# Sums of graph messages by destination: the carry as one more row of the product, and the product in two single-pass halves

## What was changed

The products of a tile get a 126th row in front of the 125 edges (TC = T + 1). Row 0 has the last destination of the tile before as its key; its values are the total of that destination, copied from row 0 of the last product in PSUM (row 0 of the match matrix's output sums what belongs to the tile's own last key, since `dkey` has that key in place 0). The match matrix is 0/1 in fp32r, one comparison in place of two; the weights move to the gathered rows, which ScalarE and VectorE split into two fp32r parts, `gh` and `gl`. One product of each part replaces the two in fp32. The carried row is split in the same way, by one ScalarE and one VectorE instruction of 1 x 512. `total`, `key_now` and their copies are gone. `res` has four buffers in place of two, and each store goes in two parts, of 112 and 13 rows. In the stage before, GpSimd prepares the new columns (five transfers in place of two, and some more small instructions; cut to four lines here).

```diff
-        dfield = whole.enter_context(nc.sbuf_tensor("dfield", [T, ET, 4], F32))
-        dprev = whole.enter_context(nc.sbuf_tensor("dprev", [T, ET + 1], F32))
-        dnext = whole.enter_context(nc.sbuf_tensor("dnext", [T, ET], F32))
-        dplace = whole.enter_context(nc.sbuf_tensor("dplace", [T, 3, ET], I32))
+        TC = T + 1
+        dcol = whole.enter_context(nc.sbuf_tensor("dcol", [TC, ET, 4], F32))
+        dkey = whole.enter_context(nc.sbuf_tensor("dkey", [TC, ET], F32))
+        dnext = whole.enter_context(nc.sbuf_tensor("dnext", [TC, ET], F32))
+        dplace = whole.enter_context(nc.sbuf_tensor("dplace", [TC, 3, ET], I32))
...
+                last_keys = by_dst[0:E, 0:1].rearrange("(t p) f -> p (t f)", p=T)[T - 1:T, :]
+                pool.dma_start(dkey[1:TC, :], by_dst[0:E, 0:1].rearrange("(t p) f -> p (t f)", p=T)).then_inc(a_field, 16)
+                pool.dma_start(dkey[0:1, :], last_keys).then_inc(a_field, 16)
+                pool.dma_start(dcol[0:1, 1:ET, 0:1].rearrange("p t f -> p (t f)"), last_keys[:, 0:ET - 1]).then_inc(a_field, 16)
...
-            stores = 32 if first else 16
+            stores = MOVED * (2 if first else 1)
             NG, NSUM = 6, 3
             with ExitStack() as ph:
                 sb, ps = holder(ph)
-                g = [sb(f"{nm}_g{b}", [T, D]) for b in range(NG)]
-                key_now = [sb(f"{nm}_key_now{b}", [T, 1]) for b in range(2)]
-                match = [sb(f"{nm}_match{b}", [T, 2, T]) for b in range(4)]
-                total = [sb(f"{nm}_total{b}", [T, D]) for b in range(2)]
-                res = [sb(f"{nm}_res{b}", [T, D]) for b in range(2)]
+                g = [sb(f"{nm}_g{b}", [TC, D]) for b in range(NG)]
+                gh, gl = ([sb(f"{nm}_{n}{b}", [TC, D], F32R) for b in range(2)] for n in ("gh", "gl"))
+                match = [sb(f"{nm}_match{b}", [TC, TC], F32R) for b in range(4)]
+                res = [sb(f"{nm}_res{b}", [TC, D]) for b in range(4)]
...
                 @block.sync
                 def _(sp):
                     def step(a):
-                        b = a.buf()
+                        b = a.buf(4)
                         sp.wait_ge(s_res, a.t + 1)
-                        sp.dma_start(neigh[bass.ds(a.t * T, T), c0:c0 + D], res[b][:, :]).then_inc(s_out[b], 16)
-                        if first:
-                            sp.dma_start(neigh1[bass.ds(a.t * T, T), :], res[b][:, :]).then_inc(s_out[b], 16)
+                        for rows in PARTS:
+                            below = slice(rows.start + 1, rows.stop + 1)
+                            sp.dma_start(neigh[bass.ds(a.t * T, T), c0:c0 + D][rows, :], res[b][below, :]).then_inc(s_out[b], 16)
+                            if first:
+                                sp.dma_start(neigh1[bass.ds(a.t * T, T), :][rows, :], res[b][below, :]).then_inc(s_out[b], 16)
                     tiles(sp, step, ET, UN)
-                    for b in range(2):
-                        sp.wait_ge(s_out[b], stores * (ET // 2))
+                    for b in range(4):
+                        sp.wait_ge(s_out[b], stores * (ET // 4))
 
...
-                        if not a.early(NG):
-                            pool.wait_ge(s_sum, a.t - NG + 1)
+                        if a.early(NG):
+                            pool.wait_ge(s_zero, a.t + 1)
+                        else:
+                            pool.wait_ge(s_gl, a.t - NG + 1)
...
                 @block.scalar
                 def _(act):
-                    def now(a):
+                    def split(a):
+                        b = a.buf()
+                        act.wait_ge(s_g[a.buf(NG)], 16 * a.use(NG) + 16)
                         if not a.early(2):
-                            act.wait_ge(s_key, a.t - 1)
-                        nc.scalar.copy(key_now[a.buf()][:, :], dfield[:, bass.ds(a.t, 1), 0:1].rearrange("p o f -> p (o f)")).then_inc(s_now, 1)
-
-                    def keep_total(a):
-                        b, b4 = a.buf(), a.buf(NSUM)
+                            act.wait_ge(s_sum, a.t - 1)
+                        nc.scalar.activation(gh[b][:, :], g[a.buf(NG)][:, :], ACT.Copy, scale=dcol[:, a.t, 1:2]).then_inc(s_gh, 1)
+
+                    def carry(a):
+                        b = a.later(1).buf()
                         act.wait_ge(s_sum, a.t + 1)
-                        nc.scalar.activation(total[b][:, :], sum_ps[b4][0:T, :], ACT.Copy).then_inc(s_tot, 1)
+                        act.wait_ge(s_gl, a.t + 2)
+                        nc.scalar.activation(gh[b][0:1, :], sum_ps[a.buf(NSUM)][0:1, :], ACT.Copy).then_inc(s_carry, 1)
 
                     def step(a):
-                        at(keep_total, a)
-                        at(now, a.later(4))
+                        at(split, a.later(1))
+                        if 0 <= a.c < ET - 1:
+                            carry(a)
                         if a.c >= 0:
                             for k in share(k0, k1, a.c, ET):
                                 nodes_scalar(act, k)
-                    tiles(act, step, ET, UN, before=4)
+                    for b in range(NG):
+                        nc.scalar.activation(g[b][0:1, :], neigh_b[0:1, 0:D], ACT.Copy, scale=0.0).then_inc(s_zero, 1)
+                    tiles(act, step, ET, UN, before=1)
 
                 @block.vector
                 def _(dve):
-                    nc.vector.memset(total[1][:, :], 0.0).then_inc(s_zero, 1)
-
                     def prepare(a):
                         b4 = a.buf(4)
                         dve.wait_ge(s_key, a.t + 1)
                         if not a.early(4):
                             dve.wait_ge(s_sum, a.t - 3)
 
-                        nc.vector.tensor_scalar(match[b4][:, 0, :], keys_rows,
-                                                dfield[:, bass.ds(a.t, 1), 0:1].rearrange("p o f -> p (o f)"),
-                                                dfield[:, bass.ds(a.t, 1), 1:2].rearrange("p o f -> p (o f)"), ALU.is_equal, ALU.mult)
-                        nc.vector.tensor_scalar(match[b4][:, 1, :], keys_rows,
-                                                dprev[:, bass.ds(a.t, 1)], None, ALU.is_equal).then_inc(s_m, 1)
+                        nc.vector.tensor_scalar(match[b4][:, :], keys_rows, dcol[:, a.t, 0:1], None, ALU.is_equal).then_inc(s_m, 1)
+
+                    def split_low(a):
+                        b = a.buf()
+                        dve.wait_ge(s_gh, a.t + 1)
+                        nc.vector.scalar_tensor_tensor(gl[b][:, :], g[a.buf(NG)][:, :], dcol[:, a.t, 1:2], gh[b][:, :].bitcast(F32),
+                                                       ALU.mult, ALU.subtract).then_inc(s_gl, 1)
+
+                    def carry_low(a):
+                        b = a.later(1).buf()
+                        dve.wait_ge(s_carry, a.t + 1)
+                        nc.vector.tensor_tensor(gl[b][0:1, :], sum_ps[a.buf(NSUM)][0:1, :], gh[b][0:1, :].bitcast(F32), ALU.subtract)\
+                            .then_inc(s_clow, 1)
 
                     def add_bias(a):
-                        b = a.buf()
-                        dve.wait_ge(s_tot, a.t + 1)
-                        if not a.early(2):
-                            dve.wait_ge(s_out[b], stores * a.use())
-                        nc.vector.scalar_tensor_tensor(res[b][:, :], sum_ps[a.buf(NSUM)][0:T, :], 1.0 if first else 1.0 / 3.0,
-                                                       neigh_b[0:T, c0:c0 + D], ALU.mult, ALU.add).then_inc(s_res, 1)
+                        b = a.buf(4)
+                        dve.wait_ge(s_sum, a.t + 1)
+                        if not a.early(4):
+                            dve.wait_ge(s_out[b], stores * a.use(4))
+                        nc.vector.scalar_tensor_tensor(res[b][:, :], sum_ps[a.buf(NSUM)][0:TC, :], 1.0 if first else 1.0 / 3.0,
+                                                       neigh_b[0:TC, c0:c0 + D], ALU.mult, ALU.add).then_inc(s_res, 1)
 
                     def step(a):
                         at(prepare, a.later(3))
+                        at(split_low, a.later(1))
+                        if 0 <= a.c < ET - 1:
+                            carry_low(a)
                         at(add_bias, a)
                         if a.c >= 0:
                             for k in share(k0, k1, a.c, ET):
...
                     def keys(a):
                         if not a.early(1):
                             pe.wait_ge(s_m, a.t)
-                        pe.wait_ge(s_now, a.t + 1)
-                        nc.tensor.transpose(keys_rows, key_now[a.buf()][:, :].to_broadcast([T, T]), ident[0:T, 0:T]).then_inc(s_key, 1)
-
-                    def own_sums(a):
-                        b4, b, n = a.buf(4), a.buf(NSUM), a.use(NG)
+                        nc.tensor.transpose(keys_rows, dkey[:, a.t:a.t + 1].to_broadcast([TC, TC]), ident[0:TC, 0:TC]).then_inc(s_key, 1)
+
+                    def sums_of(a):
+                        b = a.buf(NSUM)
```

(71 more changed lines are left out.)

## The computation

```python
def _graph_conv(x, W0, W1, b, diag, edge_vals, edge_src, edge_dst):
    self_term = diag[:, None] * (x @ W0)
    msgs = edge_vals[:, None] * (x @ W1)[edge_src]
    neigh = jax.ops.segment_sum(msgs, edge_dst, num_segments=n)
    return jax.nn.relu(self_term + neigh + b)
...
h = _graph_conv(x, W0_1, W1_1, b1, diag, edge_vals, edge_src, edge_dst)
h = _graph_conv(h, W0_2, W1_2, b2, diag, edge_vals, edge_src, edge_dst)
return (h + x) * 0.5
```

## Baseline

| | |
|---|---|
| median of 3 runs | 1403.19 us |
| profiled execution, its own time | 1400.53 us |
| span of its trace | 1398.6 us |
| TensorE (PE) busy | 1164.7 us, 83% |
| VectorE (DVE) busy | 853.0 us, 61% |
| GpSimd (POOL) busy | 858.2 us, 61% |
| ScalarE (ACT) busy | 591.3 us, 42% |
| granted TensorE clock, mean | 0.921 of full speed |
| products of the first sum | from 633.0 to about 790 us |
| products of the second sum | from about 943 to 1088.8 us |

### One profiled run, no edit

The page is one execution under the profiler, slowest core; times in us unless marked ns, Lnnn a source line. Parts: engine busy times, 40 slices in busy tenths (PEclk is TensorE's granted clock), DMA queues, the critical chain, the costliest instruction groups (busy, mean ns, idle before and its releaser), DMA issues. The chain is left out here.

```text
span 1398.6 us, 17311 instructions
## 1 busy us (share of the span) xinstructions
PE 1164.7 (83%) x5207; PEld 887.9 (63%) x5207; DVE 853.0 (61%) x2037; ACT 591.3 (42%) x1013; POOL 858.2 (61%) x830
## 2 busy tenths in 40 slices
PE   3488888946588899976999958895999799989996
PEld 1366666734476678852677746773767588777774
DVE  2555555628678776522677725452777577767675
ACT  2335555613134444421444424431444465555563
POOL 7066666528477466548666557774665487777762
PEclk8699999977589999996999979997999899999998
DMA  9133333241133433335444412222444224444431
GB/s 205 54 78 89 91 90 91 67 122 53 45 83 78 75 89 99 102 89 177 152 142 141 121 53 75 74 79 84 139 132 126 72 86 120 137 138 136 130 105 57
DMA packets 92569, 142.49 MB, mean 102 GB/s; under 512 B 45243, under 2 KB 45533, under 8 KB 92227
## 3 DMA queue, kind: packets, MB, share of 16 engines
q0 software_dynamic: 59296, 88.52, 23.6%
q1 hardware_dynamic: 31817, 50.36, 12.0%
q10 hardware_dynamic: 1364, 2.50, 0.8%
HBM read 101.15 MB, written 61.82 MB: 117 GB/s over the span
## 5 line engine op out<-in xcount | busy, mean ns | idle before, releaser
L1584 POOL DMA_INDIRECT out<-n_s,node_of x79 | 80.6, 1020 | 151.7 <-ACT n_s L1644 90.1
L186 PE MATMUL n_mm<-w_dense_hi,n_hi 128*128 128x512 f32 (+1 forms) x316 | 136.9, 433 | 10.3 <-PEq L156 9.1
L186 PE MATMUL n_mm<-w_slot_hi,n_hi 128*128 128x512 f32 (+1 forms) x316 | 131.8, 417 | 3.8 <-DVE n_s L1720 3.7
L186 PE MATMUL n_mm<-w_dense_lo,n_hi 128*128 128x512 f32 (+1 forms) x316 | 125.7, 398 | 0.0
L186 PE MATMUL n_mm<-w_slot_hi,n_lo 128*128 128x512 f32 (+1 forms) x316 | 125.4, 397 | 0.0
L186 PE MATMUL n_mm<-w_dense_hi,n_lo 128*128 128x512 f32 (+1 forms) x316 | 125.4, 397 | 0.0
L186 PE MATMUL n_mm<-w_slot_lo,n_hi 128*128 128x512 f32 (+1 forms) x316 | 125.1, 396 | 0.0
L1568 POOL TENSOR_TENSOR n_xs<-n_xs,half_c 128x512 f32<-128x512 f32 (+1 forms) x79 | 102.9, 1302 | 1.8
L328 ACT ACTIVATE waste<-key_row,key_col 125x2500 bf16<-125x2500 f32 x40 | 94.7, 2368 | 5.7 <-PEq L156 5.7
L1550 POOL DMA_INDIRECT n_xs<-in_x,node_of x79 | 79.6, 1008 | 25.4 <-issue 25.4
L1536 POOL DMA_INDIRECT node_fields<-table,node_of x79 | 79.3, 1004 | 23.8 <-issue 23.7
(11 more groups left out here) (314 smaller groups left out, 3446.7 us busy)
## 6 DMA issues: line engine op xcount, KB each, us to landing
neigh<-c_res SPq DMA_DIRECT2D x60, 250.0 KB
vrow<-by_src SPq DMA_DIRECT2D x20, 224.0 KB
xrow<-x_by_src SPq DMA_DIRECT2D x20, 224.0 KB
x_new<-u SPq DMA_DIRECT2D x20, 224.0 KB
z_rows<-z SPq DMA_DIRECT2D x20, 224.0 KB
z_rows<-h_z SPq DMA_DIRECT2D x20, 224.0 KB
m_all<-in_L_gnn_W SPq DMA_DIRECT2D x3, 1024.0 KB, 10.7
later_w<-in_L_gnn_W POOLq DMA_DIRECT2D x4, 512.0 KB, 4.8
```

The lines of the kernel that those rows point to most:

```text
L186: last = nc.tensor.matmul(bank[0:m, :], a[:, k, 0:m], b[:, k, :], start=(n == 0), stop=(n == 3 * KC - 1))
L1584: self.pool.indirect_dma_start(out, bass.IndirectOffsetOnAxis(ap=node_of[0:m, c:c + 1], axis=0), s2[c % NS][0:m, :], None, bounds_check=se ...
```

## Measured

The kernel now needs 3.5% more time.

The change made the kernel slower: 1450.93 us (median of 4 runs, 1447.77 to 1453.79) against 1400.72 us before (median of 4), a ratio of 1.0352 with a 95% interval of 1.0303 to 1.0400. The forecast was 1370 us. The profiled execution has a span of 1446.0 us, 47.4 us more than before.

The account below looks back on a forecast made before the run. TensorE was taken to bound most of both sums, until VectorE becomes the limit. 26 us from some 13 tiles of each sum and 8 us from stores, together about 34 us, gave 1370 us, range 1350 to 1392.

Parts of the forecast that it names:

- TensorE saves nearly as much as said: Edge tiles of both sums: single-pass fp32r products take about 0.47 us in place of 1.7, saving TensorE 1.25 us a tile.
- VectorE's work was right too: Step with an edge and a node tile: split and carry passes add about 0.9 us to VectorE's 6.2, giving 7.1 us.
- VectorE then just leads, and I count on 1.0 us a tile: Where TensorE is full, some 13 tiles of each sum: VectorE becomes the limit and 1.0 us a tile goes, 26 us.
- gain nothing: Steps without a node tile, about 2 us long: sum, carry copy, low part and next sum stay as long; no gain.
- The 8 us for the stores: Start of the first sum: four buffers and split stores take perhaps 8 of 19.3 us of store waits off the end.
- The other side: Carry chain through in-order ScalarE and VectorE queues delays every sum about 1.5 us: 1420 us; slower by over 1%: 0.06.
- the expected gain: Whole kernel: 26 us from the tiles where TensorE is full and 8 us from the stores, together about 34 us.

## Afterwards

### Why the prediction was wrong

**The main cause.** The change lost 50 us because it put two round trips between ScalarE and VectorE into every edge tile, and VectorE's queue became the chain that sets the pace of both sums. Of a step with a node tile VectorE waits 1.24 us for ScalarE's high part of the split and 0.71 us for ScalarE's copy of the carried row; the step went from 8.28 to 9.99 us, and one without a node tile from 2.06 to 2.91. Of the 1.71 us more, 0.92 is VectorE's work (6.32 to 7.24) and 0.79 its waits (1.96 to 2.75, as two older waits of 1.16 us went). The work alone would have fitted: 7.24 and the old wait of 0.80 make 8.04 us, below the 8.28 that TensorE had set. The last bias addition of the first sum came 23.8 us later (815.28 against 791.44), the first of the second sum 24.9 and the last 48.7 us later (1138.72 against 1089.99): the loss is in the two sums, half in each. With the same instructions and the split moved one tile ahead in both queues the kernel took 1406.0 us, and with the carry's hand-off moved too 1400.0. With the carry left out altogether (its 0.6 us of VectorE's work a tile too) and the split's hand-off kept it took 1401.8: either hand-off alone costs little, and it takes both to make the steps that long. The time follows, to about 5 us, the length of three steps of the second sum, two with a node tile and one without (mean of four such groups):

| kernel | three steps, us | time, us |
|---|---|---|
| before | 18.6 | 1400.7 |
| before, with the extra passes on VectorE | 18.8 | 1402.7 |
| the change | 22.9 | 1450.9 |
| the change, split a tile earlier | 19.5 | 1406.0 |
| the change, split and carry earlier | 18.9 | 1400.0 |
| the change without the carry | 19.0 | 1401.8 |
| the change without the carry, split earlier | 16.6 | 1372.6 |

**What was right.** TensorE saves nearly as much as said: the two products of a tile take 0.54 us in place of 1.7, 1.2 us less where 1.25 were counted on. VectorE's work was right too: 7.1 us a step were expected, 7.24 measured. The saving shows where VectorE leaves room for it: without the carry, which leaves totals out of the sums, and with the split earlier, the kernel took 1372.6 us, 1.9% less than before.

**The step that failed: "VectorE then just leads, and I count on 1.0 us a tile".** The prediction set VectorE's step equal to its busy time, 7.1 us, and counted 1.0 us of gain a tile. VectorE's queue went in order here, and its step was its work and its waits: 7.24 + 2.75 = 9.99 us. The 26% of the time in which VectorE had been idle was taken for room, but a new instruction uses that room only if its inputs are ready. Two further passes on ready data cost the kernel before about 2 us (1402.66 against 1400.87 beside it), although they added 48 us of VectorE's busy time (853.0 to 900.8 us); the change added less (40.3 us), with hand-offs, and cost 50. The prediction costed the new instructions by their durations and didn't look at what stands ahead of them in the other engine's queue. ScalarE's split stands behind the node tile's last instruction, which waits for VectorE's last node result. The carry copy waits for the split's low part, although the sum that it copies has long been there: in one step of the changed kernel the sum's second product starts at 1046.47 us and the copy only at 1049.35.

The Trainium skill, PSUM — Partial Sum Buffer, section "Engine vs sequencer instructions", calls the queues of ScalarE and VectorE strict FIFO; the trace agrees, as the split starts at 1047.77 without idle time behind the node instruction ahead of it (1047.05, 0.81 us long). The Trainium skill, Perfetto Trace Analysis, section "Identifying the Most-Contended Engine", says to optimize the engine with the highest occupancy first, and to judge TensorE not by its matmul busy share but by its FLOPs (not worked out here) and its weight loads. By the weight loads the trace agrees: in the changed kernel, from 1020 to 1060 us, VectorE has 71% and TensorE's weight loads have 57% (22.86 of 40 us), and what moved the time was VectorE's waits. TensorE's matmul busy share, 75% there, would have named the wrong engine.

**Steps without a node tile "gain nothing".** The chain of sum, carry copy, low part and next sum was taken to be as long as before. They lost 0.85 us each (2.06 to 2.91): the carry copy waits for the split's low part on VectorE here too, and VectorE's four passes and a wait of 0.71 us for that copy make up the step.

**The 8 us for the stores didn't come.** Four result buffers and split stores took the store waits away, 19.3 us of them, and nothing off the end. VectorE and GpSimd around the fifth tile of the first sum, first of the kernel before and then of the changed one:

```profile
651.85 1.28 POOL L1568 TENSOR_TENSOR n_xs<-n_xs,half_c 128x512 f32<-128x512 f32 x1
...
656.08 0.69 DVE L1892 SCALAR_TENSOR_TENSOR c_res<-c_sum,neigh_b 125x512 f32<-125x512 f32 x1 [6.40 <-DMA neigh<-c_res]
656.69 0.68 DVE L1661 BATCH_NORM_STATS2 n_st<-n_xs 128x6 f32<-128x512 f32 x1
...
661.17 0.69 DVE L1892 SCALAR_TENSOR_TENSOR c_res<-c_sum,neigh_b 125x512 f32<-125x512 f32 x1 [2.17 <-DMA neigh<-c_res]
```

```profile
631.77 1.12 POOL L1854 DMA_INDIRECT c_g<-z_rows,dplace  x1 [6.38 <-ACT c_g L1888]
...
654.78 1.28 POOL L1578 TENSOR_TENSOR n_xs<-n_xs,half_c 128x512 f32<-128x512 f32 x1
...
656.10 0.69 DVE L1671 BATCH_NORM_STATS2 n_st<-n_xs 128x6 f32<-128x512 f32 x1 [6.92 <-POOL n_xs L1578]
...
661.72 0.67 DVE L1918 SCALAR_TENSOR_TENSOR c_res<-c_sum,neigh_b 126x512 f32<-126x512 f32 x1
```

Where VectorE waited 6.40 us for a store it now waits 6.92 us for GpSimd's first node addition, and the fifth tile's bias addition is at the same place (661.17, 661.72). Part of the store wait lay in the shadow of that addition, which ended at 653.13 in the kernel before; the rest went because it now ends at 656.06. About 2 us of this delay is the change's own: GpSimd's first gather of the sum stands 6.38 us behind the instruction before it, waiting for ScalarE to set the new row of `g` to zero, where it was 4.40. Behind that, the 2.17 us for a store gave way to the two new waits for ScalarE, 1.24 and 0.71.

**The other side was named, and sized too small.** The carry chain through in-order queues was given 1.5 us a tile and 1420 us, with a chance of 6%. It came true, and the time was 31 us above it. The delay sat in VectorE's queue, not in the sums, and the split's hand-off added to that of the carry: 1.7 us more in steps with nodes and 0.85 in the others, for both together and with TensorE's saving already in it.

**Where the expected gain went.** With both hand-offs moved out of the steps with nodes the kernel is level with before, not 30 us faster: such a step is 7.87 us, VectorE's work plus the old wait of 0.80 us, and its steps without nodes are longer than before (18.57 less 2 x 7.87 leaves 2.83 us, against 2.06), with a wait of 0.57 us for the split still in them. What TensorE saves, VectorE's extra passes and that wait use up. With the carry left out and the split early the time was 27 us shorter, so VectorE's queue is the limit there.

### What to carry to other kernels

Before moving work to an engine with idle time, write its queue down in order for one step, with the engine that feeds each instruction and that engine's own queue: the step is work plus waits, and a hand-off to another in-order engine and back can cost what stands ahead in that engine's queue, not only the instruction's duration. If an instruction's inputs are ready a tile earlier, put it a tile earlier in both queues, with one more buffer; here that alone was worth 45 us. And a wait that goes away counts only if the next one behind it is earlier; look for that one first.

### What was not expected of the hardware

VectorE and ScalarE took as long for one row as for 125 or 126: the low part of the carry on 1x512 took 0.68 us beside 0.67 us of the bias addition on 126x512, and ScalarE's copy of 1x512 took 0.59 us beside 0.60 us for its copy of 125x512 in the kernel before. The Trainium skill, VectorE: DVE Perf Modes, section "The TRN2 errata — SBUF-src ops pay a fixed extra latency per instruction", gives VectorE's cycles as a fixed part and the elements along the free dimension, with no term for the rows, and these numbers agree. Carrying a single row saved nothing on these engines; the prediction had counted on that for VectorE.

TensorE's clock fell after its waits. The changed kernel in the second sum:

```profile
1053.79 0.39 PE L186 MATMUL n_mm<-w_slot_hi,n_lo 128*128 128x512 f32 x1
1054.02 0.47 PE L186 MATMUL n_mm<-w_slot_hi,n_hi 128*128 128x512 f32 x1
1054.29 0.63 PE L186 MATMUL n_mm<-w_slot_lo,n_hi 128*128 128x512 f32 x1
1054.71 0.63 PE L186 MATMUL n_mm<-w_slot_hi,n_lo 128*128 128x512 f32 x1
```

After the wait of 2.71 us that ends at 1053.25 the products first start 0.23 us apart and then 0.43, the higher and the lower of the engine's two levels (2.4 and 1.2 GHz); the granted clock of the stretch from 1020 to 1060 is 0.91 where it was 1.00 before. It isn't the cause of the loss: in the changed kernel VectorE's step is 9.99 us with the products 0.23 us apart (1040.59 to 1050.58) and 10.00 us with them 0.43 apart (1050.58 to 1060.58). The changed kernel has a mean granted clock of 0.900 over its span; the three kernels with the queues reordered or the carry left out have 0.909 to 0.911, and they are within 0.4% of the kernel before, which has 0.921. With the waits gone the low level does cost something: with split and carry both moved, a step with products 0.43 us apart takes 8.60 us (1005.90 to 1014.50) and not 7.87, 0.49 us of it a wait of VectorE for a dense product. Every second group of three steps has such a step there, so the mean of the groups is 18.9 us and not 18.57.
